# An LSTM and an RNN in one kernel: product M4 is added up in PSUM, and ScalarE reads its quarter

## What was changed

M4 is no longer put into the banks of `ps_ig`. It is added, without a fresh start, onto the sum M1 + M6 + M7 in `ps_proj[g]`, after ScalarE has read that sum. The group g = 0 of M4 stays where it was in TensorE's program; the group g = 1 moves behind the second layer's recurrent products and M3. ScalarE reads the finished quarter with its bias into `xz` (four activations a group, at the end of the step s = 3), once VectorE has added the old content of these rows to its other quarter. VectorE's sum `sum_c21` is gone, with the two waits of TensorE for it in the next step. The second layer's input products wait for the new reads in place of the older ones, and the operands of the next block wait for M4 in place of M3.

```diff
@@ ScalarE
+            def read_c21(k, g):
+                m = g * GROUP
+                act.wait_ge(c22_ready, k.groups_before() + g + 1)
+                act.wait_ge(m4_done, k.groups_before() + g + 1)
+                read_into(k, ps_proj[g], m, SECOND, bias[:, m:m + GROUP], range(0, 4)).then_inc(c21_ready, 1)
...
-                    act.wait_ge(m3_done, 2 * (b - DIRECT))
+                    act.wait_ge(m4_done, 2 * (b - DIRECT))
...
                         if summed and s == 3:
                             read_a2(k, 1, range(1, 4))
+                            read_c21(k, 0)
+                            read_c21(k, 1)
@@ VectorE
-            def sum_c21(k, g):
-                rows = xz[1 - k.parity][:, group_rows(g)[0], SECOND]
-                dve.wait_ge(m4_done, k.groups_before() + g + 1)
-                nc.vector.scalar_tensor_tensor(rows, as_group(ps_more[g]), unscale_x[1 - k.parity][:, :], rows,
-                                               ALU.mult, ALU.add).then_inc(c21_ready, 1)
...
-                if summed and s == 3:
-                    sum_c21(k, 0)
...
                 if summed and s == 3:
                     sum_c22(k, 1)
-                    sum_c21(k, 1)
@@ TensorE
-            def m4(k, g, t):
-
-                pe.wait_ge(z_ig_ready, t + 1)
-                group_products(ps_more[g], of_t(g, T4_NEGATIVE), X22, True).then_inc(m4_done, 1)
+            def m4(k, g):
+                pe.wait_ge(a2_read, k.groups_before() + g + 1)
+                group_products(ps_proj[g], of_t(g, T4_NEGATIVE), X22, False).then_inc(m4_done, 1)
...
-                                if k.summed_before and s == 0 and m % C == 0 and half == 0:
-                                    pe.wait_ge(c21_ready, k.groups_before() - 1 + m // C)
...
-                            pe.wait_ge(a2_read, k.groups_before())
+                            pe.wait_ge(c21_ready, k.groups_before())
...
                         m7(k, 1)
-                        m4(k, 0, t)
-                        m4(k, 1, t)
+                        m4(k, 0)
                         rnn_products(k.late_rnn_step(s))
                         m3(k, 1)
+                        m4(k, 1)
```

## The computation

```python
def _L0_cond_ref(x, h0, Wx, Wh, b):          # Wx, Wh: (512, 2048)
    xz = jnp.einsum('ntd,dk->ntk', x, Wx) + b
    def step(carry, xz_t):
        prev_h, prev_c = carry
        z = xz_t + prev_h @ Wh
        ai, af, ao, ag = jnp.split(z, 4, axis=1)
        next_c = jax.nn.sigmoid(af) * prev_c + jax.nn.sigmoid(ai) * jnp.tanh(ag)
        next_h = jax.nn.sigmoid(ao) * jnp.tanh(next_c)
        return ((next_h, next_c), next_h)
    ...
def _L1_cond_ref(x, h0, Wx, Wh, b):          # Wx, Wh: (512, 512)
    xw = jnp.einsum('ntd,dh->nth', x, Wx) + b
    def step(h_prev, xw_t):
        h_next = jnp.tanh(xw_t + h_prev @ Wh)
        return (h_next, h_next)
    ...
x = x + _L0_cond_ref(x, cond_1024, L0_cond_Wx, L0_cond_Wh, L0_cond_b)
x = x + _L1_cond_ref(x, cond_1024, L1_cond_Wx, L1_cond_Wh, L1_cond_b)
```

## Baseline

| | before |
|---|---|
| time, median of 3 runs | 1754.47 us |
| the profiled execution, its own time / span | 1755.39 us / 1753.6 us |
| TensorE (PE) busy | 1664.9 us, 95% |
| VectorE (DVE) busy | 1406.8 us, 80% |
| ScalarE (ACT) busy | 861.9 us, 49% |
| granted clock of TensorE | 0.998 |
| VectorE's sums of M4 (L823), 56 of them | median 745 ns |

### One profiled run, no edit

The page is one execution under the profiler, slowest core; times in us unless marked ns, Lnnn a source line. Parts: engine busy times, 40 slices in busy tenths (PEclk is TensorE's granted clock), DMA queues, the critical chain, the costliest instruction groups (busy, mean ns, idle before and its releaser), DMA issues.

```text
span 1753.6 us, 70861 instructions
## 1 busy us (share of the span) xinstructions
PE 1664.9 (95%) x32336; PEld 1624.5 (93%) x32336; DVE 1406.8 (80%) x2952; ACT 861.9 (49%) x2116; POOL 20.0 (1%) x42
## 2 busy tenths in 40 slices
PE   4899999999999999999999999999999999999997
PEld 3788899999999999999999999999999999999996
DVE  7877787888788888778888788888778788878877
ACT  3544444545444545444555445555454455454453
POOL 0000000000000000000000000000000000000000
PEclk9999999999999999999999999999999999999999
DMA  6102100000000000000000000000000000000000
GB/s 248 56 14 74 38 15 26 27 26 27 8 21 26 27 26 27 3 27 27 26 27 27 3 27 27 27 26 23 7 27 27 26 27 15 15 27 27 14 15 26
DMA packets 17261, 52.92 MB, mean 30 GB/s; under 512 B 1472, under 2 KB 1600, under 8 KB 16960
## 3 DMA queue, kind: packets, MB, share of 16 engines
q1 hardware_dynamic: 16816, 48.25, 7.6%
q10 hardware_dynamic: 144, 0.13, 0.0%
HBM read 31.60 MB, written 16.78 MB: 28 GB/s over the span
## 4 chain that ended last, share of the span: by engine, by line
DVE 64%; ACT 19%; issue 10%; PE 6%; DMA 0%; DVEq 0%; POOL 0%; ACTq 0%; POOLq 0%
DVE z_ig L831 5%; DVE z_fo L831 5%; DVE z_fo L828 5%; DVE z_ig L828 5%; ACT y_hi L615 3%; DVE rnn_z L828 3%; DVE h_scaled L902 3%; DVE cell L895 3%; DVE z_fo L893 3%; ACT tanh_cell L603 3%; ACT z_ig L578 3%; ACT z_fo L591 3%; DVE h_parts L907 3%; DVE arena L957 2%; DVE arena L912 2%
## 5 line engine op out<-in xcount | busy, mean ns | idle before, releaser
L1079 PE MATMUL ps_ig<-h_parts,wh_hi 128*128 128x128 f16 x3072 | 357.3, 220 | 20.0 <-DVE xz_even L823 6.7
L1079 PE MATMUL ps_fo<-h_parts,wh_hi 128*128 128x128 f16 x3072 | 354.6, 220 | 0.2 <-DVE wh_lo L702 0.2
L1080 PE MATMUL ps_ig<-h_parts,wh_lo 128*128 128x64 f16 x3072 | 352.7, 193 | 0.0
L1080 PE MATMUL ps_fo<-h_parts,wh_lo 128*128 128x64 f16 x3072 | 351.1, 193 | 0.0
L1079 PEld LDWEIGHTS ps_ig<-h_parts,wh_hi 128*128 128x128 f16 x3072 | 287.3, 98 | 25.6 <-DVE xz_even L823 8.8
L1079 PEld LDWEIGHTS ps_fo<-h_parts,wh_hi 128*128 128x128 f16 x3072 | 287.7, 98 | 0.4 <-DVE wh_lo L702 0.4
L1080 PEld LDWEIGHTS ps_ig<-h_parts,wh_lo 128*128 128x128 f16 x3072 | 274.2, 98 | 0.0
L1080 PEld LDWEIGHTS ps_fo<-h_parts,wh_lo 128*128 128x128 f16 x3072 | 273.7, 98 | 0.0
L1083 PE MATMUL ps_ig<-h_parts,wh_hi 128*128 128x128 f16 x1024 | 225.7, 220 | 0.0
L1083 PE MATMUL ps_fo<-h_parts,wh_hi 128*128 128x128 f16 x1024 | 225.3, 220 | 0.0
L536 ACT ACTIVATE rnn_z<-rnn_z 128x256 f32<-128x256 f32 x128 | 53.4, 417 | 302.5 <-DVE rnn_z L831 302.5
(11 more groups left out here) (164 smaller groups left out, 5616.7 us busy)
## 6 DMA issues: line engine op xcount, KB each, us to landing
xT<-in_x SPq DMA_DIRECT2D x32, 512.0 KB, 3.5
out<-arena SPq DMA_DIRECT2D x32, 512.0 KB, 2.8
arena<-in_Wx SPq DMA_DIRECT2D x5, 1024.0 KB, 8.6
arena<-in_Wh SPq DMA_DIRECT2D x5, 1024.0 KB, 14.0
spare<-in_Wx SPq DMA_DIRECT2D x8, 512.0 KB, 5.5
spare<-in_h ACTq DMA_DIRECT2D x1, 128.0 KB, 4.2
bias<-in_biases SPq DMA_DIRECT2D x1, 10.0 KB, 11.7
```

The source lines that it names most:

```text
L1079: nc.tensor.matmul(whole, hi, both, start=(k == 0), stop=False)
L1080: nc.tensor.matmul(first, lo, upper, start=False, stop=False)
```

## A guess before measuring

The prediction took TensorE to bound the kernel: 1.93 us lost less 0.64 us given back, net 1.3 us a block, 36 us over 28 blocks, plus 1 to 2 us for ScalarE, gave 1792 us, range 1782 to 1803.

## Measured

The kernel now needs 2.5% more time.

The changed kernel takes 1798.19 us, the median of 4 runs (1797.15 to 1798.56), against 1754.43 us (1753.9 to 1755.25) for the kernel before on the same chip: 43.8 us more, a ratio of 1.0246 with a 95% interval of 1.0234 to 1.0259. The span of the profiled execution grew from 1753.6 to 1796.8 us, at a granted clock of 0.998 in both.

What follows compares the result with a forecast made beforehand.

Steps and rivals of the forecast that it cites:

- TensorE bounds the kernel and has no gap in the fourth step: Whole kernel: TensorE busy 95% of the span, in strict program order, without a gap in the fourth step of 28 blocks.
- 1.93 us are lost: End of each block's fourth step: M3, then M4 wait for ScalarE's reads; next step starts at 906.25 instead of 904.32.
- 0.64 given back: Next step's first gates: the fifth chunk's wait goes, as it started at 906.32 where 905.68 was possible.
- ScalarE's extra 3.0 us: Eight small reads added to ScalarE delay tanh and next gates about as much as TensorE is late; 1 to 2 us overall.
- VectorE's relief: Two sums of 0.75 us removed from VectorE, with a TensorE wait in the next step; claimed to lie off the path.
- The way to the other side: ScalarE's last read of M7's sum moves into gaps, both waits vanish: 18 us less, 1736 us; faster by over 0.2%: 0.05.

## Review

### Why the prediction was right in its number and wrong in its reason

The main cause of the 43.8 us: the change put eight small reads (0.37 us each, 3.0 us a block) into ScalarE's queue ahead of the second layer's tanh, where ScalarE had 1.40 us of room, and VectorE waited 2.15 us for that tanh before it took up the next step's gates. Eight activations of that length, put into the kernel before at that place with nothing else changed, cost 37.3 us. The 6.5 us between the two are, by my estimate, the time for which the last four reads waited for M4's second group on TensorE: 0.27 us a block in the timeline, 7.8 us over the run.

A second cause lies beside it, nearly as long. On TensorE the second group of M3 and then that of M4 wait for late reads by ScalarE, and TensorE comes 1.3 us later a block to the second layer's products. With the new reads cut to a quarter, which leaves part of the input products out, 29.5 us were left, and with half of them moved behind the tanh 29.2 us: that is TensorE's lateness. The two do not add up: both start at the output's sum of the fourth step, they run side by side but for the wait for M4, and the longer one counts. Both had to be shortened in one run, by new places for ScalarE's reads alone, to come down to 7.7 us over the kernel before.

- *TensorE bounds the kernel and has no gap in the fourth step.* That the fourth step had no gap is right, but that TensorE sets the time is the step that failed first. In the kernel before, TensorE was busy 95% of the time, but it waited 22.1 us at M3 for ScalarE, all in the third step, and 13.2 us in the next block's first step for VectorE; and the chain that ended last ran 64% over VectorE, 19% over ScalarE and 6% over TensorE. TensorE had about 0.2 us of room a block: M4's second group moved back alone made it 0.46 us late and the block only 0.24 us longer. The Trainium skill, Perfetto Trace Analysis, section Identifying the Most-Contended Engine, sends the reader to the engine with the highest occupancy, and judges TensorE by its MFU and the busy share of its weight loads (LDWEIGHTS) in place of its matmuls. That share was 93% here, so by this rule too TensorE comes first; the runs do not bear it out, as eight activations added on ScalarE, busy 49%, with TensorE's program untouched, cost 37.3 us.
- *The second group of M3 waits for the read of the difference, that of M4 for the read of M7's sum; 1.93 us are lost, 0.64 given back, net 1.3 us a block.* Right as an account of TensorE: 1.08 and 0.87 us of new waits, 0.64 given back, and TensorE 1.33 us later at the second layer's products. As a price it was too high by TensorE's room: where TensorE alone set the time, the block grew by 1.10 to 1.12 us in place of 1.3.
- *ScalarE's extra 3.0 us delay the tanh and the gates about as much as TensorE is late, so 1 to 2 us in all.* The step that failed in substance. The length was right, and so was the likeness: the gates started 1.59 us later and TensorE's products 1.33 us later. But of two delays of like size I took one as the cause and the other as its shadow. ScalarE's delay needs no late TensorE, as the 37.3 us of the eight activations alone show, and in the changed kernel it is the longer one. The Trainium skill, PSUM — Partial Sum Buffer, section Engine vs sequencer instructions, says that the queues of ScalarE and VectorE are strictly first in, first out. The trace agrees: the tanh's input was ready at about 926.0 (its sum on VectorE ran from 925.49 for 0.48 us), ScalarE took it up at 928.34 behind the reads and two conversions of the next operands (`x_hi`), and VectorE idled for it in front of gates that did not need it.
- *VectorE's relief lies off the path.* Wrong for the kernel before: the second sum (905.51 to 906.17 before) stood in VectorE's stretch from the output's sum to the gates. With ScalarE's reads out of the way that stretch was 0.34 us shorter than in the kernel before. In the changed kernel the relief brought nothing, since the wait for the tanh swallowed it.
- *The way to the other side: ScalarE reads M7's sum earlier by itself, both waits vanish, 1736 us.* It did not come: both waits stood in the changed kernel, 27 of M4's for 18.5 us. With these reads put early by hand M4's wait went, M3's stayed, and the kernel took 1777.5 us.
- *1792 us, 1782 to 1803.* The measured 1798.2 us lie inside because the delay that I priced is only 0.26 us a block shorter than the one that counted (1.33 against 1.59), 7 us in 28 blocks. That nearness is a property of this kernel, not of the reasoning, and so the number came out by luck.

What stays open: how the 1.59 us a block divide between ScalarE's own work (1.32) and its wait for M4 (0.27) is read off the timeline and fits the 37.3 us, but no run took away that wait alone.

### What to carry to other kernels

Where engines hand a step to each other in a ring, a busy share of 95% does not name the one that sets the time: follow the chain of waits, and where two delays end at nearly the same moment, price each by itself, since the longer one counts and mending that one gives back no more than the difference. Work that is moved to a half-idle engine is paid at its place in that engine's queue: the Trainium skill, Perfetto Trace Analysis, section Optimizing Scalar/DVE Operations, suggests ScalarE for some of VectorE's work where VectorE is saturated, and here, with ScalarE busy 49% of the time, two sums of 0.75 us became eight reads of 0.37 us ahead of the tanh that VectorE waits for, and the kernel lost 43.8 us; eight such activations alone, added to the kernel before, cost 37.3 us. Before such a move, look up which instruction stands behind the new work and how long the engine idled in front of it: here 1.40 us, against 3.0 us of new work.

### What the runs showed of the hardware

A read with bias and scale of 128x128 from PSUM takes ScalarE about 0.37 us in a row (seven in 2.54 us, four in 1.50 us). Activations of 128x112 from a float16 weight in SBUF into a float16 scratch took 0.38 us each (eight in 3.07 us), so the smaller size and the other memory and type together saved nothing; which of them cost what, no run separates. VectorE's one sum over four such quarters took 0.75 us, half of ScalarE's four reads.
